# Super tokens summed in 32-column stationaries, four cell rows side by side, then folded

## Chip, core and metric

The kernel runs on one core of a Trainium2 chip. TensorE (PE in the profile, its weight loads PEld), VectorE (DVE), ScalarE (ACT), GpSimd (POOL) and the DMA queue of SyncE (SP) run side by side and wait for each other by semaphores. The metric is the device time of one execution in microseconds; 469.71 before, the median of 3 runs (469.58 to 469.73).

## What is computed

One block of a vision network over 4 images of 96 channels and 56 x 56 pixels, all in float32: super-token attention, then a mixture of four experts per pixel. Only the super tokens matter here. An image is cut into 7 x 7 cells of 64 pixels; each pixel has a softmax over the nine cells around its own.

```python
sf = xg.mean(axis=(3, 5))                                  # cell means
sf9 = unfold3(sf).reshape(B, C, 9, n).transpose(0, 3, 1, 2)
aff = softmax(einsum('bnpc,bnck->bnpk', pix, sf9) * scale) # pixel to 9 cells
aff_sum = fold3(aff.sum(2)...)                             # per cell
sft = einsum('bnpc,bnpk->bnck', pix, aff)
sft = fold3(sft...) / (aff_sum + 1e-12)                    # super tokens
qkv = einsum('oc,bchw->bohw', qkv_w, sft)                  # attention over 49 cells
...                                                        # projection, back to the pixels
t = t + sum over experts of gate * w2(gelu(w1(layernorm(t))))
```

## The kernel before

Images are numbered 0 to 3. An image is 25 tiles of 128 pixels (two cells each, ordered by cell); seven cells, a row of the grid, are three and a half tiles. The mixture of an image runs in 25 slots (`SLOTS`), each a unit of four tiles with one expert. In slot i PE runs `first_layer(i + 2)` (L1451, L1457), the bias product `second_bias(i)` (L1434), which waits until DVE has added the slot before (`sum_done`), and `second_layer(i)` (L1481 with hh, L1486 with hl; L1473 in a few slots with float32). ACT forms the Gelu (L778) and its float16 copy hh (L786), DVE the rest hl (`low_part`, L1112), the sum over the experts (`add_expert`, L1128), and the normalisation of the coming units (`normalise`, L1023). POOL splits the normalised tokens (`tokens_low`, L548).

The attention of image b + 1 is laid between these products: the table `EARLY` gives a slot and a half (0 ahead of `first_layer`, 1 ahead of `second_layer`) to each step, here (3, 1), (4, 0), (4, 1) and (5, 0) to the four quarters of the super-token sum `SFT`. A side step's result lies in the bank `SIDE` and is read by the engine in `READER`. Image 0 runs ahead of all slots, in the order of the list `first`, with five banks in turn (`ROTATE`); `FILL` gives a number of idle products (`keep_busy`, L1493) behind some of its steps.

The super-token sum: DVE (`scale_affinities`, L260) writes the scaled affinities of a tile into 81 columns, one for each cell of the padded 9 x 9 grid, 27 of them (three rows of nine, K9) not zero, and half a tile apart where a tile lies in two grid rows. PE (`sum_super`, L1309) adds 25 products of 81 stationary and 102 moving columns (96 channels, 4 gate logits, and two columns for the sums), all into one group of 81 partitions. DVE divides (`super_normalised`, L938 to L941), PE turns the result back (L1327), ACT copies it (L700), and the queries follow (L1333, read by DVE at L948), then the scores (L1343, two groups of 64 partitions, four products each, read at L957). Beside this ACT and POOL split the affinities into two float16 parts (L688, `affinities_low` L533), which PE transposes in image 0 (L1320).

In image 0 the weights are also prepared. DVE forms the low parts of the second bias and weights in `split_weights` (b_low and w_lo, L1084), POOL subtracts a row from the first weights (L592), ACT writes the scaled w2_f (`scale_weights`). DVE takes the statistics of image 2's tokens (L872) in the gaps.

Of the kernel before, what the change touches and what calls it, by code (L numbers as in the profile page):

```python
# [16 lines left out]
G = H // SP  # L17
# [42 lines left out]
CELL_COPIES, LOGIT_COPIES = 40, 4  # L60

# [70 lines left out]
def constants():  # L132
# [15 lines left out]
    return (table.astype(np.float32), row.astype(np.float32), cells.astype(np.float32), near.astype(np.float32))  # L148


def build(nc, x, xtok, table, inner, cells, near, wqkv, wproj, bproj, projx, gate_w, gate_b, w1, b1, w2, b2, out):

    with ExitStack() as ctx:
# [46 lines left out]
        affr = sb("affr", [PT, PAIRS * (TR * NP + 2 * GP)])  # L200
# [48 lines left out]
        def super_weight(t):  # L249
            return affr[:, t * NP:(t + 1) * NP]  # L250

        def scale_affinities(engine, k0, k1):

            wide = affr[:].rearrange("p (k q) -> p k q", k=PAIRS)[:, :, 0:TR * NP].rearrange("p k (j n) -> p k j n", j=TR)
# [18 lines left out]
            tab_in small_in gatew_in weights_in w1_in near_in cells_in xa_in0 xa_in1 xa_in2 xa_in3  # L273
# [14 lines left out]
        READER = {"SF": "act", "CEN": "act", "LOG": "dve", "SFT": "dve", "AFT": "act", "SUPT": "act", "QKV": "dve",  # L288
# [5 lines left out]
                 + [(0, "SFT", 0), (0, "SUPT", 0), (0, "AFT", 0), (0, "QKV", 0), (0, "AFT", 1), (0, "SCO", 0),  # L294
# [43 lines left out]
        def read_at(b, slot, half):  # L338
# [5 lines left out]
                (0, "SFT", 0): 5, (0, "AFT", 0): 1, (0, "AFT", 1): 1, (0, "PRT", 0): 5, (0, "HET", 0): 1, (0, "PRO", 1): 6, (0, "PIX", 3): 2, (1, "SF", 3): 3,  # L344
# [99 lines left out]
        def _(sp):  # L444
# [8 lines left out]
            load_channels(0)  # L453
            load_tokens(1)
# [9 lines left out]
            sp.wait_ge(S["w_hi"], 4)  # L464
# [154 lines left out]
        def _(act):  # L619
# [175 lines left out]
            scale_weights()  # L795
# [57 lines left out]
        def _(dve):  # L853
# [71 lines left out]
            def affinities_scaled(b):  # L925
                dve.wait_ge(S["scale_ready"], 2 * b + 2)
                dve.wait_ge(S["side_done"], number[(b - 1, "SFT", 0)] + 1)
# [7 lines left out]

            def super_normalised(b):
                bank = opened((b, "SFT", 0))
# [137 lines left out]
            def split_first_weights():  # L1075
                dve.wait_ge(S["w_hi"], 4)
# [3 lines left out]
            def split_weights():  # L1080
                dve.wait_ge(S["w_hi"], 2)
                for hi, lo, src in ((b2_hl[0:1, :], b2_low[:], b2_st[:]),
                                    (w2_hi[:].rearrange("p a c -> p (a c)"), w2_lo[:].rearrange("p a c -> p (a c)"), w2_st)):
                    dve.scalar_tensor_tensor(out=lo, in0=src, scalar=WS, in1=hi, op0=ALU.mult, op1=ALU.subtract  # L1084
                                             ).then_inc(S["weights_set"], 1)

            def side_read(v):
# [3 lines left out]
                elif kind == "SFT":  # L1091
                    super_normalised(b)
# [156 lines left out]
        def _(pe):  # L1249
# [51 lines left out]
            def sum_super(b, part, parts):  # L1301
                v = (b, "SFT", 0)
                if part == 0:
                    bank(v)
                for t in share(T, part, parts):
                    if t in HALF_T:
                        pe.wait_ge(S["affr_ready"], 2 * b + HALF_T.index(t) + 1)
                    n = tokens_of(t)
                    ins = pe.matmul(place(v)[0:NP, 0:XC], super_weight(t)[0:n, :], xt[0:n, b, t, :], start=(t == 0),  # L1309
                                    stop=(t == T - 1), skip_group_check=True)  # L1310
                if part == parts - 1:
                    ins.then_inc(S["side_done"], 1)
# [11 lines left out]
            def turn_super_back(b):  # L1324
                pe.wait_ge(S["side_dve"], reads_up_to((b, "SFT", 0)))
# [67 lines left out]
            def side(v, part=0, parts=1):  # L1393
# [7 lines left out]
                elif kind == "SFT":  # L1401
                    sum_super(b, part, parts)
# [184 lines left out]
```

## Time and profile before

The page of the profiled execution gives these numbers.

| what | before |
|---|---|
| median of 3 runs | 469.71 us |
| profiled execution | span 467.6 us |
| PE busy, PEld busy | 457.2 us (98%), 330.4 us (71%) |
| DVE, ACT, POOL busy | 406.7 (87%), 340.1 (73%), 155.5 us (33%) |
| granted TensorE clock | 1.000 |
| longest group on DVE | L1112, 91 x 1773 ns |
| the super-token products L1309 | 200 records of 250 ns (median), 2 to a product |

A record of PE lasts longer than the distance to the next, since products are pipelined: how long a stretch takes is read from the starts. A float32 product shows as two records. The last product or load ahead of a wait tells who was waited for in brackets.

### The profile page before, as it was taken

The numbers are of one execution on the slowest core, as the hardware profiler recorded it, in microseconds if no ns is written. First come the engines' busy times: TensorE is split into PE (matmuls) and PEld (weight loads), VectorE is DVE, ScalarE is ACT, GpSimd is POOL, SyncE is SP. The second block draws the span as 40 slices with busy tenths as digits, with TensorE's granted clock in tenths as the row PEclk, the third lists the DMA queues.
The fourth block names the chain that finished last, engine by engine and source line by source line (L and its number), as shares of the span: only waits on it lengthen the run. The fifth ranks groups of instructions, "written<-read, shape, count | busy, mean of one in ns | idle before, by whom it ended". The sixth has DMA issues, their size and how long they took to land.

```text
span 467.6 us, 14037 instructions
## 1 busy us (share of the span) xinstructions
PE 457.2 (98%) x5742; PEld 330.4 (71%) x5742; DVE 406.7 (87%) x1094; ACT 340.1 (73%) x323; POOL 155.5 (33%) x297
## 2 busy tenths in 40 slices
PE   9899999999999999999999999999999999999996
PEld 5778766776777876776787876766666656666665
DVE  6687899879899989988899898978999888998886
ACT  1035348787978768778877768778978877999983
POOL 4153137530350882140360742140370840111100
PEclk9999999999999999999999999999999999999999
DMA  8749029053210246034200241025200322342100
GB/s 244 226 156 236 21 33 172 19 94 63 46 32 4 53 53 140 18 70 87 46 18 18 55 52 37 18 55 103 43 21 19 55 50 37 41 64 52 28 18 21
DMA packets 65324, 30.63 MB, mean 66 GB/s; under 512 B 63230, under 2 KB 63366, under 8 KB 64869
## 3 DMA queue, kind: packets, MB, share of 16 engines
q1 hardware_dynamic: 64146, 27.45, 28.7%
q10 hardware_dynamic: 1114, 2.29, 1.5%
q8 instruction: 45, 0.74, 0.7%
q14 instruction: 19, 0.16, 0.1%
HBM read 12.33 MB, written 4.82 MB: 37 GB/s over the span
## 4 chain that ended last, share of the span: by engine, by line
PE 70%; DVE 17%; ACT 5%; issue 4%; POOL 3%; DMA 1%; SPq 0%; DVEq 0%; ACTq 0%; POOLq 0%
PE ps L1451 20%; PE ps L1481 18%; PE ps L1486 8%; PE ps L1457 5%; DVE xt L1128 3%; PE ps L1309 3%; PE ps L1294 3%; DVE hl L1112 3%; PE ps L1271 3%; ACT h L778 3%; PE ps L1473 2%; PE ps L1389 2%; DMA xt<-xtok 1%; DVE xs L1023 1%; DVE st L997 1%
## 5 line engine op out<-in xcount | busy, mean ns | idle before, releaser
L778 ACT ACTIVATE h<-ps 128x1536 f32<-128x1536 f32 (+1 forms) x100 | 142.4, 1425 | 56.0 <-PE ps L1457 55.6
L1112 DVE TENSOR_TENSOR hl<-h,hh 128x1536 f16<-128x1536 f32 (+1 forms) x91 | 160.9, 1773 | 7.2 <-issue 6.9
L786 ACT CAST hh<-h 128x1536 f16<-128x1536 f32 (+1 forms) x91 | 133.3, 1465 | 2.9
L1128 DVE SCALAR_TENSOR_TENSOR xt<-ps,gl,xt 128x96 f32<-128x96 f32 (+1 forms) x400 | 99.8, 309 | 22.6 <-PE ps L1486 17.5
L548 POOL TENSOR_TENSOR x<-xs,x 128x384 f16<-128x384 f32 (+1 forms) x28 | 35.2, 1256 | 217.8 <-ACT x L743 217.8
L1481 PE MATMUL ps<-w_hi,hh 128*128 128x96 f16 x1092 | 104.5, 207 | 0.0
L1481 PE MATMUL ps<-w_lo,hh 128*128 128x96 f16 x1092 | 103.8, 206 | 0.0
L1481 PEld LDWEIGHTS ps<-w_hi,hh 128*128 128x128 f16 x1092 | 92.7, 98 | 11.0 <-issue 7.2
L1481 PEld LDWEIGHTS ps<-w_lo,hh 128*128 128x128 f16 x1092 | 94.1, 98 | 0.0
L1451 PE MATMUL ps<-xhl,w_b 128*128 128x512 f16 (+1 forms) x336 | 85.9, 352 | 0.0
L1451 PE MATMUL ps<-xhl,w_a 128*128 128x512 f16 (+1 forms) x336 | 85.7, 353 | 0.0
L1486 PE MATMUL ps<-w_hi,hl 128*128 128x96 f16 x1092 | 61.4, 206 | 0.2
L1451 PEld LDWEIGHTS ps<-xhl,w_b 128*128 128x128 f16 x336 | 33.5, 106 | 29.3
L1486 PEld LDWEIGHTS ps<-w_hi,hl 128*128 128x128 f16 x1092 | 51.1, 98 | 1.8 <-DVE hl L1112 1.8
L1457 PE MATMUL ps<-xhl,w_c 32*128 32x512 f16 (+1 forms) x336 | 40.8, 358 | 0.0
L1451 PEld LDWEIGHTS ps<-xhl,w_a 128*128 128x128 f16 x336 | 28.4, 104 | 12.0 <-issue 0.9
L1457 PEld LDWEIGHTS ps<-xhl,w_c 32*128 32x128 f16 x336 | 10.9, 91 | 35.9 <-issue 34.8
L1434 PE MATMUL ps<-b_hl,ones 32*128 32x384 f16 x100 | 33.2, 332 | 1.9 <-DVE xt L1128 1.6
L1294 PEld LDWEIGHTS ps<-sfw,xch 103*128 103x128 f32 (+1 forms) x224 | 27.8, 179 | 4.6 <-issue 2.5
L1294 PE MATMUL ps<-sfw,xch 103*128 103x124 f32 (+3 forms) x224 | 30.0, 264 | 0.1
L1271 PEld LDWEIGHTS ps<-cellw,xt 128*96 128x96 f32 (+1 forms) x200 | 23.0, 163 | 5.1 <-issue 1.8
L1023 DVE TENSOR_SCALAR xs<-xt,rstd,mr 128x95 f32<-128x95 f32 x92 | 26.3, 345 | 0.0
(169 smaller groups left out, 557.0 us busy)
## 6 DMA issues: line engine op xcount, KB each, us to landing
xch<-x SPq DMA_DIRECT2D x4, 1176.0 KB, 10.5
out<-xt SPq DMA_DIRECT2D x24, 192.0 KB, 2.3
xt<-xtok SPq DMA_DIRECT2D x4, 663.0 KB, 12.0
xt<-xtok SPq DMA_DIRECT2D x4, 612.0 KB, 9.3
h<-w ACTq DMA_DIRECT2D x2, 570.0 KB
h<-w ACTq DMA_DIRECT2D x1, 576.0 KB
xhl<-x SPq DMA_TRANSPOSE x28, 3.7
wqkv_sb<-wqkv ACTq DMA_DIRECT2D x1, 228.0 KB
```

The source lines that it names most:

```text
L548: pool.tensor_tensor(x16[:, rows, :, C:128], xs[:, rows, :].rearrange("p t (k c) -> p t k c", k=3), x16[:, rows, 0, 0:C].rearrange("p t (k ...
L778: act.activation(h32[:, i % 3, :, 0:width(i)], z, ACT.Gelu, scale=1.0 / WS).then_inc(S["h_ready"], 1)
L786: act.copy(hh[:, i % 3, :, 0:width(i)], h32[:, i % 3, :, 0:width(i)]).then_inc(S["hh_ready"], 1)
L1112: dve.tensor_tensor(hl[:, i % 2, :, 0:n], h32[:, i % 3, :, 0:n], hh[:, i % 3, :, 0:n], ALU.subtract).then_inc(S["hl_ready"], 1)
L1128: ins = dve.scalar_tensor_tensor(out=xt[0:n, b, t, 0:C], in0=ps[0:n, sum_bank(i), j * C:(j + 1) * C], scalar=gl[0:n, b % 2, t, e:e + 1], i ...
L1271: ins = pe.matmul(place(v)[0:C, 2 * j:2 * j + 2 * copies].rearrange("p (r c) -> p r c", c=2), xt[0:n, b, t, 0:C], cellw[0:n, t, :].unsquee ...
L1294: ins = pe.matmul(place(v)[p0:p1, at:at + copies * NLOG].rearrange("p (r n) -> p r n", n=NLOG), xch[:, t * PT + p0:t * PT + p1], sfw[:, r, ...
L1434: pe.matmul(y, ones16[0:ZONE, :], bias, start=True, stop=False, skip_group_check=True)
L1451: pe.matmul(ps[:, CH * (i % 2) + c, k * m:(k + 1) * m], ww[:, w0:w0 + 128], xhl[:, at, 0:last, part, 0:min(m, PT)], start=(part == 0), sto ...
L1457: ins = pe.matmul(ps[:, CH * (i % 2) + c, k * m:(k + 1) * m], w1_c[rows, e + k, :], xhl[rows, at, 0:last, 2, 0:min(m, PT)], start=False, s ...
L1481: pe.matmul(y[:, j, :], hh[:, i % 3, c, n:n + PT], ww[:, e * CH + c, :], start=False, stop=False, skip_group_check=True)
L1486: ins = pe.matmul(y[:, j, :], hl[:, i % 2, c, n:n + PT], w2_hi[:, e * CH + c, :], start=False, stop=(j == TU - 1 and c == CH - 1), skip_gr ...
```

## The change

A cell row r of the grid has its own 32 columns now: its 27 affinities per pixel and five zeros. A row touches four tiles, `super_tile(r, j)`, so it is four products of 32 stationary and 102 moving columns; where a tile lies in two rows, each row has its own copy with zeros for the other's pixels. The four rows of a call write 32 partitions each of one bank, row r at 32 (r mod 4): `sum_super(b, 0)` has rows 0 to 3, 16 products, `sum_super(b, 1)` rows 4 to 6, 12 products, with the row changing fastest. DVE copies each call's result out of PSUM (`super_partial`), and `fold_super` (new kind `FLD`) multiplies the two copies by a constant 0/1 matrix that puts the 27 columns of each row at their places in the 81: two products. `super_normalised` then reads the fold's bank. The matrix is loaded by SP between the channels of image 0 and the tokens of image 1.

In image 0 the two calls and the fold stand in `first`, so the banks behind them turn by two; 8, 2 and 4 idle products stand behind them instead of 5. DVE copies the first call between the scaling and the affinities of the second half; w_lo moves behind `super_normalised`; the statistics of image 2 ahead of the queries move behind them (8 and 17 tiles instead of 6, 6 and 13). ACT's `scale_weights` moves behind the first Gelu table. In the slots the two calls have (3, 1) and (4, 1), the fold (5, 0).

```diff
-        affr = sb("affr", [PT, PAIRS * (TR * NP + 2 * GP)])
+        affr = sb("affr", [PT, PAIRS * ROW_PARTS * 2, ZONE])
+        parts_sb = sb("parts_sb", [128, 2, XC])
+        fold_sb = sb("fold_sb", [128, 2, NP])
...
-            for p0, p1, last, j0, j1, at in ((0, PT, k1, 0, 3, 0), (0, PT, lower, 4, TR, GP), (0, CELL, k1, 3, 4, 0),
-                                             (CELL, PT, lower, 3, 4, GP)):
-                ins = engine.tensor_tensor(wide[p0:p1, k0:last, j0:j1, at:at + K9], narrow[p0:p1, k0:last, j0:j1, :],
+            for p0, p1, last, j0, j1, at in ((0, PT, k1, 0, 3, 0), (0, PT, lower, 4, TR, 5), (0, CELL, k1, 3, 4, 3),
+                                             (CELL, PT, lower, 3, 4, 4)):
+                ins = engine.tensor_tensor(wide[p0:p1, k0:last, at:at + j1 - j0, :], narrow[p0:p1, k0:last, j0:j1, :],
...
-        EARLY = {(3, 1): (1, "SFT", 0, 0, 4), (4, 0): (1, "SFT", 0, 1, 4), (4, 1): (1, "SFT", 0, 2, 4),
-                 (5, 0): (1, "SFT", 0, 3, 4), (5, 1): (1, "SUPT", 0), (6, 0): (1, "QKV", 0), (6, 1): (1, "SCO", 0),
+        EARLY = {(3, 1): (1, "SFT", 0), (4, 1): (1, "SFT", 1), (5, 0): (1, "FLD", 0), (5, 1): (1, "SUPT", 0), (6, 0): (1, "QKV", 0), (6, 1): (1, "SCO", 0),
...
+            sp.dma_start(fold_sb[:].rearrange("p f n -> p (f n)"), fold).then_inc(S["fold_in"], 16)
             load_tokens(1)
...
-            sp.wait_ge(S["w_hi"], 4)
+            sp.wait_ge(S["w_hi"], 3)
...
             affinities_high(0)
-            scale_weights()
             super_turned(0)
...
             act.activation(scrap[:, 5:6], scrap[:, 0:1], ACT.Gelu)
+            scale_weights()
...
+            def super_partial(b, k):
+                bank = opened((b, "SFT", k))
+                rows = ZONE * len(super_rows(k))
+                dve.tensor_copy(parts_sb[0:rows, k, :], bank[0:rows, 0:XC]).then_inc(S["side_dve"], 1)
...
             affinities_scaled_first(1)
+            super_partial(0, 0)
             first_weights(1)
-            split_weights()
+            split_second_bias()
+            super_partial(0, 1)
             super_normalised(0)
+            split_second_weights()
             dve.wait_ge(S["pool_set"], 4)
-            statistics(2, 0, 6)
             queries(0)
-            statistics(2, 6, 12)
+            statistics(2, 0, 8)
             shift_scores(0)
-            statistics(2, 12, T)
+            statistics(2, 8, T)
...
-            def sum_super(b, part, parts):
...
-                    ins = pe.matmul(place(v)[0:NP, 0:XC], super_weight(t)[0:n, :], xt[0:n, b, t, :], start=(t == 0),
-                                    stop=(t == T - 1), skip_group_check=True)
...
+            def sum_super(b, k):
+                o = bank((b, "SFT", k))
+                pe.wait_ge(S["affr_ready"], 2 * b + k + 1)
+                for j in range(ROW_PARTS):
+                    for r in super_rows(k):
+                        g = r % 4 * ZONE
+                        ins = pe.matmul(o[g:g + ZONE, 0:XC], affr[:, r * ROW_PARTS + j, :], xt[:, b, super_tile(r, j), :],
+                                        start=(j == 0), stop=(j == ROW_PARTS - 1), skip_group_check=True)
+                ins.then_inc(S["side_done"], 1)
+
+            def fold_super(b):
+                pe.wait_ge(S["side_dve"], reads_up_to((b, "SFT", 1)))
...
+                for k in range(2):
+                    rows = ZONE * len(super_rows(k))
+                    ins = pe.matmul(o[0:NP, 0:XC], fold_sb[0:rows, k, :], parts_sb[0:rows, k, :], start=(k == 0),
+                                    stop=(k == 1))
+                ins.then_inc(S["side_done"], 1)
```

DVE in image 0, from the last scaling of the affinities (affr) to the statistics (st), before:

```order
L260 TENSOR_TENSOR affr<-aff,affs 64x27
L933 TENSOR_TENSOR affn<-aff,affs 128x297 [waits scale_ready]
L1084 SCALAR_TENSOR_TENSOR b_low<-b_st,b_hl 1x384 [waits w_hi]
L1084 SCALAR_TENSOR_TENSOR w_lo<-h,w_hi 128x1152
L938 TENSOR_SCALAR srec<-ps 81x1 [waits side_done]
L939 TENSOR_SCALAR srec<-ps 81x1
L940 RECIPROCAL srec<-srec 81x1 [waits attn_step]
L941 TENSOR_SCALAR sftT<-ps,srec 81x96 [waits attn_step]
L872 BN_STATS st<-xt 128x6 [waits xa_in2,cell_ready,pool_set]
```

and now, up to the first product of the queries (qm):

```order
L274 TENSOR_TENSOR affr<-aff,affs 64x27
L953 COPY parts_sb<-ps 128x102 [waits side_done]
L947 TENSOR_TENSOR affn<-aff,affs 128x297 [waits scale_ready]
L1101 SCALAR_TENSOR_TENSOR b_low<-b_st,b_hl 1x384 [waits w_hi]
L953 COPY parts_sb<-ps 96x102 [waits side_done]
L957 TENSOR_SCALAR srec<-ps 81x1 [waits side_done]
L958 TENSOR_SCALAR srec<-ps 81x1
L959 RECIPROCAL srec<-srec 81x1 [waits attn_step]
L960 TENSOR_SCALAR sftT<-ps,srec 81x96 [waits attn_step]
L1105 SCALAR_TENSOR_TENSOR w_lo<-h,w_hi 128x1152
L967 TENSOR_TENSOR qm<-ps,tab 128x4x49 [waits side_done,pool_set]
```

The first copy stands ahead of affn, the second ahead of the division, and w_lo behind it, next to the queries.

PE at the turn from slot 4 to slot 5, before:

```order
L1486 MATMUL ps<-w_hi,hl 128x96 x12
L1309 MATMUL ps<-xt,affr 81x102 x7
L1451 MATMUL ps<-xhl,w_a 128x512 x3
L1451 MATMUL ps<-xhl,w_b 128x512 x3
L1457 MATMUL ps<-xhl,w_c 128x512 x3
L1434 MATMUL ps<-b_hl,ones 128x384
L1327 MATMUL ps<-tab,sftT 96x81
```

and now:

```order
L1522 MATMUL ps<-w_hi,hl 128x96 x12
L1344 MATMUL ps<-parts_sb,fold_sb 81x102 x2
L1487 MATMUL ps<-xhl,w_a 128x512 x3
L1487 MATMUL ps<-xhl,w_b 128x512 x3
L1493 MATMUL ps<-xhl,w_c 128x512 x3
L1470 MATMUL ps<-b_hl,ones 128x384
L1361 MATMUL ps<-tab,sftT 96x81
```

Seven products of the sum have given way to the two of the fold; the other 18 of the 25 have become two calls ahead of the second layers of slots 3 and 4.

DVE in slots 3 and 4 (hl is the low part, xs the normalisation, xt the sum over experts), before:

```order
L1112 TENSOR_TENSOR hl<-h,hh 128x1536 [waits y_done,hh_ready,h_ready] x2
L1023 TENSOR_SCALAR xs<-xt,rstd,mr 128x95 [waits xs_ready,norm_ready]
L1023 TENSOR_SCALAR xs<-xt,rstd,mr 128x95 x3
L1128 SCALAR_TENSOR_TENSOR xt<-ps,gl,xt 128x96 [waits sum_done,y_done]
L1128 SCALAR_TENSOR_TENSOR xt<-ps,gl,xt 128x96 x3
L1112 TENSOR_TENSOR hl<-h,hh 128x1536 [waits y_done,hh_ready,h_ready]
```

and now:

```order
L1136 TENSOR_TENSOR hl<-h,hh 128x1536 [waits y_done,hh_ready,h_ready] x2
L953 COPY parts_sb<-ps 128x102 [waits side_done]
L1042 TENSOR_SCALAR xs<-xt,rstd,mr 128x95 [waits xs_ready,norm_ready]
L1042 TENSOR_SCALAR xs<-xt,rstd,mr 128x95 x3
L1152 SCALAR_TENSOR_TENSOR xt<-ps,gl,xt 128x96 [waits sum_done,y_done]
L1152 SCALAR_TENSOR_TENSOR xt<-ps,gl,xt 128x96 x3
L1136 TENSOR_TENSOR hl<-h,hh 128x1536 [waits y_done,hh_ready,h_ready]
L953 COPY parts_sb<-ps 96x102 [waits side_done]
```

A copy out of PSUM stands between the low part and the normalisation in each of the two slots.

## Rows read from the trace of the kernel before

**Rows 1.** Busy by window: length, busy of each engine (instructions), clock, DMA share, GB/s.

```profile
48.90:71.30 22.40, 22.40 (x177) 15.65 (x176) 20.51 (x91) 7.98 (x14) 6.10 (x12) 1.00 0.15 22
71.30:87.60 16.30, 15.77 (x145) 11.35 (x144) 15.14 (x39) 13.42 (x12) 12.39 (x29) 1.00 0.67 120
183.60:194.10 10.50, 10.49 (x126) 7.11 (x124) 10.45 (x24) 6.70 (x5) 1.33 (x1) 1.00 0.24 37
194.10:211.70 17.60, 17.60 (x237) 12.93 (x234) 13.99 (x36) 14.84 (x15) 5.30 (x5) 1.00 0.38 74
```

**Rows 2.** Timeline of PE, slots 3 to 5: start, length, line, tiles, records.

```profile
191.40 1.25 PE L1309 MATMUL ps<-xt,affr 128*81 128x102 f32 x12
192.49 0.81 PE L1451 MATMUL ps<-xhl,w_a 128*128 128x512 f16 x3
...
194.07 0.33 PE L1434 MATMUL ps<-b_hl,ones 32*128 32x384 f16 x1
194.33 1.28 PE L1309 MATMUL ps<-xt,affr 128*81 128x102 f32 x12
195.45 0.20 PE L1481 MATMUL ps<-w_hi,hh 128*128 128x96 f16 x1
...
196.98 1.58 PE L1309 MATMUL ps<-xt,affr 128*81 128x102 f32 x14
198.49 0.39 PE L1451 MATMUL ps<-xhl,w_a 128*128 128x512 f16 x1
```

**Rows 3.** Timeline of DVE, slots 3 to 6, with the wait ahead in brackets.

```profile
193.03 0.98 DVE L1128 SCALAR_TENSOR_TENSOR xt<-ps,gl,xt 128x96 f32<-128x96 f32 x4
...
195.60 1.03 DVE L1023 TENSOR_SCALAR xs<-xt,rstd,mr 128x95 f32<-128x95 f32 x4
197.18 0.99 DVE L1128 SCALAR_TENSOR_TENSOR xt<-ps,gl,xt 128x96 f32<-128x96 f32 x4 [0.55 <-PE ps L1486]
...
203.80 0.25 DVE L950 COPY kk<-ps 128x98 f32<-128x98 f32 x1
```

**Rows 4.** Timeline of PE: 32-column products; the scores in two short windows.

```profile
45.56 1.39 PE L1373 MATMUL ps<-wproj_sb,aoT 97*32 97x100 f32 x14
...
39.00 0.43 PE L1343 MATMUL ps<-kk,qm 128*64 128x49 f32 x4
...
39.27 0.44 PE L1343 MATMUL ps<-kk,qm 128*64 128x49 f32 x8
```

**Rows 5.** Timeline of POOL in slot 5, and of DVE in slot 3 of image 0.

```profile
198.15 0.92 POOL L548 TENSOR_TENSOR x<-xs,x 128x384 f16<-128x384 f32 x1 [9.28 <-ACT x L743]
...
84.59 2.05 DVE L1023 TENSOR_SCALAR xs<-xt,rstd,mr 128x95 f32<-128x95 f32 x4
```

**Rows 6.** Timeline of DVE in image 0, ahead of the slots.

```profile
32.39 0.47 DVE L933 TENSOR_TENSOR affn<-aff,affs 128x297 f32<-128x297 f32 x1
...
33.24 1.34 DVE L1084 SCALAR_TENSOR_TENSOR w_lo<-h,w_hi 128x1152 f16<-128x1152 f32 x1
34.76 0.15 DVE L938 TENSOR_SCALAR srec<-ps 81x1 f32<-81x1 f32 x1 [0.18 <-PE ps L1309]
...
35.51 1.04 DVE L872 BATCH_NORM_STATS2 st<-xt 128x6 f32<-128x96 f32 x6
37.89 0.63 DVE L948 TENSOR_TENSOR qm<-ps,tab 128x196 f32<-128x196 f32 x2 [1.34 <-PE ps L1335]
...
39.98 0.36 DVE L957 TENSOR_REDUCE peak<-ps 128x4 f32<-128x196 f32 x1 [0.17 <-PE ps L1343]
```

**Rows 7.** POOL in image 0, all of L533 (ns min/median/max), and PE's transposes.

```profile
33.72 2.16 POOL L533 TENSOR_TENSOR aff<-affn,aff 128x675 f16<-128x675 f32 x1 [4.09 <-ACT aff L688]
35.83 3.44 POOL L592 TENSOR_TENSOR h<-h 95x1536 f32<-95x1536 f32 x1
...
L533 POOL TENSOR_TENSOR aff<-affn,aff x4: 1426/1429/2158, 33.7 to 313.3; 128x675 f16<-128x675 f32 x4
...
35.98 0.56 PE L1320 MATMUL ps<-ident,aff 128*96 128x128 f16 x7
```

More of the change, by code:

```diff
@@ L60 @@
 CELL_COPIES, LOGIT_COPIES = 40, 4
+ROW_PARTS = 4
 NORMAL = {3: 3, 4: 4, 8: 5, 10: 6}
@@ L147, in constants, with build @@
     near = np.tile(np.concatenate([near, np.zeros((G, E))], axis=1), (1, G))
-    return (table.astype(np.float32), row.astype(np.float32), cells.astype(np.float32), near.astype(np.float32))
-def build(nc, x, xtok, table, inner, cells, near, wqkv, wproj, bproj, projx, gate_w, gate_b, w1, b1, w2, b2, out):
+    fold = np.zeros((128, 2, NP))
+    for r in range(G):
+        for k in range(K9):
+            fold[r % 4 * ZONE + k, r // 4, (r + k // GP) * GP + k % GP] = 1.0
+    return (table.astype(np.float32), row.astype(np.float32), cells.astype(np.float32), near.astype(np.float32),
+            fold.reshape(128, 2 * NP).astype(np.float32))
+def build(nc, x, xtok, table, inner, cells, near, fold, wqkv, wproj, bproj, projx, gate_w, gate_b, w1, b1, w2, b2, out):
     with ExitStack() as ctx:
@@ L247, in build, with super_rows, super_tile @@
         hl = sb("hl", [128, 2, CH, UT], F16)
-        def super_weight(t):
-            return affr[:, t * NP:(t + 1) * NP]
+        def super_rows(k):
+            return range(4 * k, min(G, 4 * k + 4))
+        def super_tile(r, j):
+            return r * TR // 2 + j
         def scale_affinities(engine, k0, k1):
-            wide = affr[:].rearrange("p (k q) -> p k q", k=PAIRS)[:, :, 0:TR * NP].rearrange("p k (j n) -> p k j n", j=TR)
+            wide = affr[:, :, 0:K9].rearrange("p (k s) n -> p k s n", k=PAIRS)
             narrow = aff[:].rearrange("p (k j) n -> p k j n", k=PAIRS)
@@ L1075, in split_first_weights, with split_second_bias, split_second_weights @@
             def split_first_weights():
-                dve.wait_ge(S["w_hi"], 4)
+                dve.wait_ge(S["w_hi"], 3)
                 dve.scalar_tensor_tensor(out=w1_b[0:C, :], in0=w1_st, scalar=WS, in1=w1_a[0:C, :], op0=ALU.mult,
                                          op1=ALU.subtract).then_inc(S["weights_set"], 1)
-            def split_weights():
+            def split_second_bias():
                 dve.wait_ge(S["w_hi"], 2)
[L1082 to L1085, printed above, removed]
+                dve.scalar_tensor_tensor(out=b2_low[:], in0=b2_st[:], scalar=WS, in1=b2_hl[0:1, :], op0=ALU.mult,
+                                         op1=ALU.subtract).then_inc(S["weights_set"], 1)
+            def split_second_weights():
+                dve.scalar_tensor_tensor(out=w2_lo[:].rearrange("p a c -> p (a c)"), in0=w2_st, scalar=WS,
+                                         in1=w2_hi[:].rearrange("p a c -> p (a c)"), op0=ALU.mult, op1=ALU.subtract
+                                         ).then_inc(S["weights_set"], 1)
             def side_read(v):
@@ L1091, in side_read @@
                 elif kind == "SFT":
+                    super_partial(b, k)
+                elif kind == "FLD":
                     super_normalised(b)
@@ L1299, in logits @@
                     ins.then_inc(S["side_done"], 1)
-            def sum_super(b, part, parts):
[L1302 to L1308, printed above, removed]
-                    ins = pe.matmul(place(v)[0:NP, 0:XC], super_weight(t)[0:n, :], xt[0:n, b, t, :], start=(t == 0),
-                                    stop=(t == T - 1), skip_group_check=True)
-                if part == parts - 1:
-                    ins.then_inc(S["side_done"], 1)
+            def sum_super(b, k):
[9 more added lines that the diff above has]
+                pe.wait_ge(S["side_dve"], reads_up_to((b, "SFT", 1)))
+                if b == 0:
+                    pe.wait_ge(S["fold_in"], 16)
+                o = bank((b, "FLD", 0))
+                for k in range(2):
[3 more added lines that the diff above has]
+                ins.then_inc(S["side_done"], 1)
             def turn_affinities(b, k):
@@ L1324, in turn_super_back @@
             def turn_super_back(b):
-                pe.wait_ge(S["side_dve"], reads_up_to((b, "SFT", 0)))
+                pe.wait_ge(S["side_dve"], reads_up_to((b, "FLD", 0)))
                 o = bank((b, "SUPT", 0))
@@ L1401, in side @@
                 elif kind == "SFT":
-                    sum_super(b, part, parts)
+                    sum_super(b, k)
+                elif kind == "FLD":
+                    fold_super(b)
                 elif kind == "AFT":
@@ L1550, in lay @@
         return np.ascontiguousarray(np.asarray(a))
-    table, inner, cells, near = constants()
+    table, inner, cells, near, fold = constants()
     wqkv = np.asarray(L0_conv_qkv_w).reshape(HEADS, 3, HD, C).transpose(3, 1, 0, 2)
@@ L1568 @@
         "near": near,
+        "fold": fold,
         "wqkv": lay(wqkv),
```

12 lines of the change are left out of this document (6 added, 6 removed).

## Prediction

> **What bounds the kernel now.** I read the busy time by stretch first, since PE's mean share says nothing of a single stage. The main loop runs 25 slots per image, and the work of this change for image b+1 stands in slots 3 to 5 of image b. In the window 183.60 to 194.10 (from slot 1 to the bias product of slot 4, with the sums of image 2) DVE is busy 10.45 of 10.50 us, and PE too; from 194.10 to 211.70 PE is busy 17.60 of 17.60 and DVE only 13.99 [rows 1]. So what PE saves before 194.1 only lets it wait for DVE, and what it saves after that moves everything behind it, with 3.6 us of idle DVE to give way. The same stretch with the sums of image 1, 71.30 to 87.60, has DVE 15.14 of 16.30 with ACT 13.42, and 48.90 to 71.30 has DVE 20.51 of 22.40: a DVE chain too [rows 1]. The chain of waits puts PE at all of these places, because it follows a busy PE backwards and does not ask what else was full. The granted clock is 1.00, its upper level of 2.4 GHz, in every one of these windows [rows 1].
>
> The border is a place in the code: the bias product of slot 4 (L1434 at 194.07) waits for the DVE sum of slot 3, which runs from 193.03 [rows 2, 3]. Behind it stand the third and the fourth quarter of the old sum: 194.33 to 195.45, 1.12 us, and 196.98 to 198.49, 1.51 us. Ahead of it stands the second, 191.40 to 192.49, 1.09 us [rows 2]; the first lasts as long.
>
> **The new sums on PE.** A 32-column stationary with 100 moving float32 columns is in the trace: 14 records in 1.39 us, and a record lasts 0.25, so a record each 0.088 us in one column group [rows 4]. That is what the 81-column ones take: narrow stationaries gain nothing by themselves. Side by side is bounded by the score products of 64 columns: in one group four records begin within 0.21 us (0.43 less a record of 0.22), and when the second group has joined, eight begin within 0.22 us [rows 4]. Two groups thus run at full rate beside each other. That three or four do, no row shows; I take it, as the two show no loss. Then the first call (16 products, four groups) and the second (12 products, three groups) both have 8 records in a group: 7 steps of 0.088 are 0.62, and entering and leaving another tile shape costs 0.1 each (the fourth quarter has only two records more than the third, of 64 rows, and lasts 0.39 us longer, where 0.18 were due) [rows 2]. So 0.8 us a call; from above 2.3 us if the groups run one after another (24 x 0.088 + 0.2). The fold is 4 records of the old shape, 0.4 us.
>
> **Images 1 to 3.** Slot 3: the call stands ahead of the border, so its saving is lost; but DVE gets a copy of 128x102 from PSUM between its subtraction and its normalisation. The nearest row is the copy kk of 128x98, 0.25 us [rows 3]. It lies on the full DVE: +0.25. Slot 4: 0.8 instead of 1.12, -0.32. Its copy on DVE is covered by the 0.55 us that DVE waits at 197.18 [rows 3]. Slot 5: 0.4 instead of 1.51, -1.11. The fold's wait costs nothing: its copy is done some 0.8 us before PE ends slot 4's products. Together -1.2 an image.
>
> One collision takes some of it back. The first layer of slot 6 loses the quarter ahead of it (1.09) and a shorter call (0.3), so ACT's cast, and POOL's subtraction that follows it at 198.15 (0.92 us) [rows 5], come about 1.4 us earlier, near 196.75; DVE's normalisation of 195.60, 1.03 us long [rows 3], is pushed by two copies to 196.1 to 197.1. Beside a POOL instruction of two inputs the same four DVE instructions took 2.05 instead of 1.03 us [rows 5]. Which comes first is within 0.1 us. Price 0 to 0.6 each; I take 0.4 for image 1, where POOL is the busier, and 0.2 for images 2 and 3: -0.8, -1.0, -1.0. Sum -2.8.
>
> **The prologue (image 0).** The weights of the second half are ready at 32.39. Before, DVE then formed affn, b_low and w_lo, and its wait for the sum was only 0.18 (L938 at 34.76) [rows 6]. Now: copy of the first call to 32.64; affn 0.25 later, and with it ACT's casts and POOL's subtraction L533; the second call runs 32.4 to 33.3 on PE; second copy after b_low, 33.5 to 33.75; fold 33.8 to 34.4; normalisation 34.4, whose next instruction can start 0.75 later (34.76 to 35.51) [rows 6], at 35.2, and the super tokens are turned back right after. The transposes of the affinities (35.98) wait for L533, which ran from 33.72 for 2.16 us [rows 7]. It is 1.43 in the three other images; here w_lo lay beside it. With w_lo moved behind the normalisation L533 runs 33.97 to 35.40, and the transposes come at 35.5: -0.5. Of this 0.2 goes where 8 statistics (0.17 each) instead of 6 stand between the queries and the scores, for which DVE waited only 0.17 [rows 6]. So -0.3, and behind 48.9 the DVE chain carries it on.
>
> The moved w_lo is the doubtful edit. Its cover is DVE's wait of 1.34 us ahead of the queries at 37.89 [rows 6]. It is ready at 35.2, while L533 is still reading, and right behind L533 POOL has L592, 3.44 us [rows 7]. The 0.7 us that L533 lost beside w_lo say that one of the two waits for the other. The Trainium skill, SBUF — State Buffer, Who interferes with whom, states this as a lock for whole instructions: a DVE instruction with two SBUF inputs and a GpSimd one that reads SBUF exclude each other, and the one that starts first blocks the other; by that rule the sum above stands if w_lo starts ahead of L592, and is 2.7 us worse if L592 does (the second rival); the trace agrees with the lock.
>
> At nothing: the load of the fold matrix (83 KB) ahead of image 1's tokens, since DVE waits on logits and not on those tokens before its first softmax; the smaller memset, which ended ahead of a wait for tokens; scale_weights, moved to ACT's idle time behind 49.7 and needed only by the first second layer; the 9 more filler products, which fit in PE's waits. SP now waits for three instead of four ACT weights, the same instruction as before. If one of these covers were gone it would cost its length, 0.3 to 1.2 us.
>
> **Sum.** -2.8 - 0.3 = -3.1. The profiled execution took 467.6, the median of the runs 469.71, so 2.1 us lie outside the span and are not touched: 469.7 - 3.1 = 466.6, a span of 464.5. With calls of 0.7 and no collision it is 465.2; with calls of 1.1 and all collisions 467.9.
>
> **Rivals.**
> *w_lo behind L592.* L592 then holds DVE to 38.8, w_lo ends at 40.1, the queries come 2.2 us later than before, the scores 2.4: 2.7 us against the forecast, 469.3. For it: 0.2 us of margin in a chain of six estimates. Against: w_lo waits already when L533 ends.
> *The groups run one after another.* Then the first call takes 3.0 where 2.2 stood ahead of the border, +0.6 after the small wait at it; the second 2.3 instead of 1.12, +1.2; the fold -1.1: +0.7 an image, 2.1 in all. In the prologue the super tokens come 1 us late and w_lo surely falls behind L592: +2.4. 474.2, slower. It decides from the point at which the second call lasts 1.12 + 1.11 - 0.25 = 2.0 us, a record each 0.075 us in place of 0.03. Against: the eight records in 0.22 [rows 4].
> *Nothing is kept.* The saving after the border is lost to collisions of DVE and POOL and to ACT, and the three copies stay: +0.75 - 0.3, 470.2. Against: 3.6 us of idle DVE [rows 1].
> *All is kept.* If the chain of waits were right, all four quarters counted: 4.84 - 2.0 = 2.8 an image, 460.9. Against: the full DVE ahead of the border.
>
> **How the numbers follow.** Forecast 0.52, w_lo 0.22, one after another 0.10, nothing kept 0.12, all kept 0.04. A difference below 0.2% (0.94 us, the bound at 468.8 and 470.6) can't be told from no change. Faster: forecast and all kept 0.56, and 0.10 of the cases near 469.3 to 470.2, where their own spread and partial forms reach below 468.8: 0.66. Same: 0.20 of these. Slower: one after another, and the upper tail of nothing kept: 0.14. The range goes from the forecast's lower end, 465.2, over w_lo's case to the middle of nothing kept, 470.2; some 0.2 lie outside. The forecast alone is 465.2 to 467.9.
>
> **What would show it.** The calls near 0.8 us from their first record to the next line; the bias of slot 4 still waiting for DVE and by 0.25 later relative to slot 1; from slot 5 on a gain of about 1 us an image; L533 at 1.43; w_lo starting between L533 and L592. I am wrong if L592 ends before w_lo starts, if a call lasts near 2 us, if DVE's normalisation in slot 4 takes 2 us in every image, or if the granted clock falls while PE waits in the prologue.

## The result, and the profile after

| | before | after |
|---|---|---|
| median of 4 runs | 469.72 us (469.58 to 470.10) | 466.37 us (465.23 to 466.78) |
| ratio, 95% interval | | 0.9926 [0.9914, 0.9937] |
| profiled execution, span | 467.6 us | 464.0 us |
| PE, PEld busy | 457.2, 330.4 us | 448.3, 319.8 us |
| DVE, ACT, POOL busy | 406.7, 340.1, 155.5 us | 407.3, 339.8, 156.2 us |

The forecast was 466.6. In a second comparison, on another chip, the same kernel took 467.14 (466.60 to 467.57, ratio 0.9942 [0.9930, 0.9955]); why it spreads more than the kernel before, as far as the runs show it, is told with the experiments.

Where the 3.6 us of the two spans lie is read from the starts of the bias products (L1434 before, L1470 now), since every slot has one:

| sums of | place | before | after | difference | that step |
|---|---|---|---|---|---|
| image 0 | first slot of all | 67.53 | 67.09 | -0.44 | prologue -0.44 |
| image 1 | slot 4 | 87.60 | 87.29 | -0.31 | +0.13 |
| | slot 5 | 93.43 | 91.94 | -1.49 | -1.18 |
| | slot 6 | 98.08 | 97.08 | -1.00 | +0.49 |
| image 2 | slot 4 | 194.07 | 193.20 | -0.87 | +0.17 |
| | slot 5 | 199.90 | 197.62 | -2.28 | -1.41 |
| image 3 | slot 4 | 300.27 | 298.14 | -2.13 | +0.17 |
| | slot 5 | 306.11 | 302.56 | -3.55 | -1.42 |
| | last slot of all | 462.05 | 458.47 | -3.58 | |

Between these places the difference stays the same to a few hundredths. So the prologue gave 0.44, image 1 0.56, image 2 1.28 and image 3 1.27.

Busy time of the two stretches that answer to [rows 1] (from slot 1 to the bias product of slot 4, and from there as far as before):

```profile
182.57:193.23 10.66, 9.33 (x134) 5.59 (x132) 10.61 (x25) 8.01 (x6) 1.33 (x1) 1.00 0.36 36
193.23:209.42 16.19, 16.19 (x236) 11.58 (x236) 14.01 (x37) 13.54 (x15) 5.32 (x5) 1.00 0.51 73
```

Ahead of the border DVE is as full as before (10.61 of 10.66), and PE has become idle by 1.33: its saving is lost there. Behind it PE is full again, in a stretch that is 1.41 shorter. PE's timeline of the same slots, the answer to [rows 2]:

```profile
187.71 0.91 PE L1333 MATMUL ps<-xt,affr 128*32 128x102 f32 x32
...
193.20 0.33 PE L1470 MATMUL ps<-b_hl,ones 32*128 32x384 f16 x1 [1.32 <-DVE xt L1152]
193.46 0.90 PE L1333 MATMUL ps<-xt,affr 128*32 128x102 f32 x24
194.29 0.22 PE L1517 MATMUL ps<-w_hi,hh 128*128 128x96 f16 x1
...
195.83 0.55 PE L1344 MATMUL ps<-parts_sb,fold_sb 128*81 128x102 f32 x4
196.22 0.81 PE L1487 MATMUL ps<-xhl,w_a 128*128 128x512 f16 x3
```

The second call takes 0.83 (193.46 to 194.29) where a quarter took 1.12, the fold 0.39 where the last one took 1.51, and the bias product waits 1.32 for DVE's sum. DVE beside it, image 2 first, then image 1:

```profile
191.04 0.25 DVE L953 COPY parts_sb<-ps 128x102 f32<-128x102 f32 x1
191.21 1.03 DVE L1042 TENSOR_SCALAR xs<-xt,rstd,mr 128x95 f32<-128x95 f32 x4
...
194.90 1.02 DVE L1042 TENSOR_SCALAR xs<-xt,rstd,mr 128x95 f32<-128x95 f32 x4
...
89.00 1.99 DVE L1042 TENSOR_SCALAR xs<-xt,rstd,mr 128x95 f32<-128x95 f32 x4
```

and POOL, image 1 first:

```profile
89.13 1.10 POOL L562 TENSOR_TENSOR x<-xs,x 128x384 f16<-128x384 f32 x1 [3.10 <-ACT x L757]
...
195.75 0.95 POOL L562 TENSOR_TENSOR x<-xs,x 128x384 f16<-128x384 f32 x1 [7.92 <-ACT x L757]
```

The copy moves what follows by 0.17 (191.04 to 191.21), less than its length. In image 1 POOL's subtraction falls into the normalisation, which takes 1.99 instead of 1.02; in image 2 it comes when three of the four instructions are done, and costs nothing.

In the prologue, in the order DVE, POOL, PE:

```profile
35.12 1.46 DVE L1105 SCALAR_TENSOR_TENSOR w_lo<-h,w_hi 128x1152 f16<-128x1152 f32 x1
37.48 0.63 DVE L967 TENSOR_TENSOR qm<-ps,tab 128x196 f32<-128x196 f32 x2 [0.90 <-PE ps L1369]
```

```profile
33.94 1.42 POOL L547 TENSOR_TENSOR aff<-affn,aff 128x675 f16<-128x675 f32 x1 [2.53 <-ACT aff L702]
35.33 4.54 POOL L606 TENSOR_TENSOR h<-h 95x1536 f32<-95x1536 f32 x1
```

```profile
35.47 0.56 PE L1354 MATMUL ps<-ident,aff 128*96 128x128 f16 x7
```

POOL's low part of the affinities (L533 before, L547 now) is down from 2.16 to 1.42, the transposes come 0.51 and the queries 0.41 earlier than in [rows 6, 7]. Of the 0.44 that is left at the first slot, 0.08 is only an earlier start of this run, as the last scaling of the affinities shows (before, then now):

```profile
31.56 0.80 DVE L260 TENSOR_TENSOR affr<-aff,affs 128x162 f32<-128x162 f32 x4
31.48 0.80 DVE L274 TENSOR_TENSOR affr<-aff,affs 128x162 f32<-128x162 f32 x4
```

Counted from this start, the first bias product comes after 35.61 instead of 35.97; in the nine traces of this text with the new prologue as it stands, the difference is 0.27 to 0.36, and 0.32 or more in eight of them.

In the changed kernel w_lo starts 0.21 ahead of L606 (L592 before), which now takes 1.10 longer; nobody waits for that.

### The profile page after: what moved, and what is told of

It is laid out like the page before. It is cut to its first block, busy times and chain, and to the rows that moved or that the text cites. A ratio compares the mean times of both kernels' runs of the same rounds, so it can differ in the third digit from the quotient of the medians.

```text
span 464.0 us, 14152 instructions
## 1 busy us (share of the span) xinstructions
PE 448.3 (97%) x5791; PEld 319.8 (69%) x5791; DVE 407.3 (88%) x1102; ACT 339.8 (73%) x323; POOL 156.2 (34%) x297
## 4 chain that ended last, share of the span: by engine, by line
PE 63%; DVE 21%; ACT 6%; issue 5%; POOL 3%; DMA 1%; SPq 0%; DVEq 0%; ACTq 0%; POOLq 0%
PE ps L1487 19%; PE ps L1517 17%; PE ps L1522 8%; PE ps L1493 4%; DVE xt L1152 4%; DVE hl L1136 4%; ACT h L792 3%; PE ps L1320 3%; PE ps L1297 3%; PE ps L1509 2%; DVE xs L1042 2%; PE ps L1423 2%; ACT hh L800 1%; DMA xt<-xtok 1%; DVE st L1016 1%
## 5 line engine op out<-in xcount | busy, mean ns | idle before, releaser
L562 POOL TENSOR_TENSOR x<-xs,x 128x384 f16<-128x384 f32 (+1 forms) x28 | 35.4, 1263 | 213.6 <-ACT x L757 213.6
L1470 PE MATMUL ps<-b_hl,ones 32*128 32x384 f16 x100 | 33.2, 332 | 6.0 <-DVE xt L1152 5.8
L1042 DVE TENSOR_SCALAR xs<-xt,rstd,mr 128x95 f32<-128x95 f32 x92 | 27.3, 355 | 0.0
L1529 PE MATMUL ps<-ones 128*128 128x384 f16 x130 | 26.0, 340 | 1.0 <-POOL ones L535 1.0
```

Of the source, the lines that this page charges most:

```text
L562: pool.tensor_tensor(x16[:, rows, :, C:128], xs[:, rows, :].rearrange("p t (k c) -> p t k c", k=3), x16[:, rows, 0, 0:C].rearrange("p t (k ...
L1042: ins = dve.tensor_scalar(xs[:, t, 0:C - 1], xt[:, b, t, 0:C - 1], rstd2[:, t:t + 1], mr[:, t:t + 1], ALU.mult, ALU.add)
L1470: pe.matmul(y, ones16[0:ZONE, :], bias, start=True, stop=False, skip_group_check=True)
```

## The experiments

All times are medians, beside the kernel before on the same chip (469.6 to 469.8 in each set). "Changed kernel" is the one of the diff; it gave 466.37 and 467.14.

**The changed kernel again.**

> The changed kernel once more, as the measure for its variants. Its four runs had spans of 463.0 to 464.7 us, where those of before lie within 0.5. If the spread comes from w_lo and L606 (0.21 us between their starts in the trace), there are two levels some 2.7 us apart; if not, single times stay within 465.2 to 466.8 and the trace shows w_lo starting ahead of L606 again.

467.14; w_lo starts at 35.45, 0.21 ahead of L606 at 35.66, so that race is not the cause of the spread. The five runs have a mean granted clock of 1.000 (466.60) and of 0.995 or 0.996 (467.01 to 467.57). A cause of a part of it came into sight in the next traces.

**Work added ahead of the border, and behind it.** In `sum_super`, for images 1 to 3:

```diff
-                for j in range(ROW_PARTS):
-                    for r in super_rows(k):
+                for _ in range(2 if b > 0 and k == 0 else 1):   # k == 1 in the second kernel
+                    for j in range(ROW_PARTS):
+                        for r in super_rows(k):
...
```

> The 16 products of the first call run twice in images 1 to 3 (the second time writes the same sums again): about 0.85 us more of PE in slot 3 of each image, ahead of the bias product of slot 4. Theory (DVE is the bound ahead of that product; PE waits 2.04 us there in image 1 and 1.32 in image 2): nothing is lost, 466.4 within 0.3. In image 1 even 0.4 may be won, 466.0, as ACT's cast and POOL's L562 come 0.85 later and DVE's normalisation then starts ahead of them. Rival (a busy PE is the bound everywhere, as the chain of waits has it): 3 x 0.85 more, 468.9.

465.76 (465.70 to 465.99): with 0.7 us more of PE in each image it is faster. Image 1 alone wins: its bias products stand 0.20 later than in the changed kernel up to slot 4, since this run started later, and 0.50 earlier from slot 6 on (0.22 won at slot 5, 0.48 at slot 6). Images 2 and 3 add nothing, up to a drift of 0.1 over all later slots. DVE's normalisation of image 1 now stands ahead of POOL's subtraction:

```profile
89.20 1.03 DVE L1042 TENSOR_SCALAR xs<-xt,rstd,mr 128x95 f32<-128x95 f32 x4
90.03 0.97 POOL L562 TENSOR_TENSOR x<-xs,x 128x384 f16<-128x384 f32 x1 [3.80 <-ACT x L757]
```

The border and the collision are both shown, and the collision had cost image 1 0.70.

> The 12 products of the second call run twice in images 1 to 3: about 0.8 us more of PE in slot 4, behind the bias product. Theory (PE is the bound behind it): images 2 and 3 lose 0.75 each; image 1 only some 0.4, as PE waits 0.49 there for the turned super tokens: +1.9, 468.3. Rival (what limits is the DVE chain behind the bias product too): under 0.5 in all, 466.8.

469.78 (468.09 to 470.50): 2.6 slower than the changed kernel beside it. In images 2 and 3 the call is 0.71 longer and the bias product of slot 5 0.70 and 0.71 later; a further 0.32 and 0.31 are lost at slot 6, because the copy pushes DVE's normalisation into POOL's subtraction (1.89 instead of 1.02 in both images). So a length of PE behind the border is paid in full, ahead of it not at all. Image 1 lost 1.57 instead of 0.4, and the windows of this trace say why; the wait ahead of them is PE's timeline at the bias product of slot 4 of image 0:

```profile
84.00:88.00 4.00, 1.96 (x24) 0.83 (x25) 4.00 (x11) 3.88 (x3) 1.96 (x3) 1.00 0.00 0
88.00:92.00 4.00, 4.00 (x73) 3.70 (x65) 2.15 (x6) 2.32 (x4) 1.31 (x2) 0.57 0.24 63
92.00:96.00 4.00, 4.00 (x62) 2.88 (x58) 3.31 (x9) 1.36 (x2) 0.00 (x0) 1.00 0.52 90
```

```profile
87.31 0.33 PE L1472 MATMUL ps<-b_hl,ones 32*128 32x384 f16 x1 [2.04 <-DVE xt L1152]
```

PE had stood idle for 2.04 us, and the granted clock fell to its lower level, 1.2 GHz, for some 3.4 us (0.57 over the whole window). The changed kernel has the same wait of 2.04 at 87.29; its two profiled runs kept 1.00, other runs of it did not. By kernels (the experiments behind this one included):

| kernel | idle ahead of that product | runs with a mean clock under 0.997 |
|---|---|---|
| before | 0.53 | 0 of 50 |
| one group after another, first call twice, second call ahead | 0.91, 1.34, 1.21 | 0 of 13 |
| changed kernel (both comparisons) | 2.04 | 5 of 9 |
| second call twice | 2.04 | 6 of 10 |
| copies on ACT | 1.87 | 3 of 4 |

In one kernel and on one chip the runs with the lower mean clock are 1.4 us longer (second call twice: 470.10 against 468.68) and 1.1 (copies on ACT: 466.58 against 465.53). In the changed kernel itself it is 0.8 in the first comparison (466.78 against a mean of 465.99) and 0.65 in the second (a mean of 467.25 against 466.60). So the clock accounts for some 0.7 us of its spread; the four runs that kept it still lie between 465.23 and 466.60, and of that the traces show only some 0.3 to 0.4, in when and how fast the prologue runs. The fall behind this wait stands in the traces of three variants (second call twice, copies on ACT, w_lo ahead of the second copy), while the two of the changed kernel and that of w_lo behind three statistics, with the same wait, kept the clock there. No run of the changed kernel that lost it has a trace here.

**One column group after another** (images 1 to 3).

```diff
-                for j in range(ROW_PARTS):
-                    for r in super_rows(k):
+                order = [(r, j) for j in range(ROW_PARTS) for r in super_rows(k)]
+                for r, j in (sorted(order) if b > 0 else order):
```

> In images 1 to 3 the four products of one row follow each other, instead of the row changing fastest: the same products, one column group after another. Theory (the call is short because the groups run side by side): a record each 0.088 us, the first call 2.9 us instead of 0.9, the second 2.2 instead of 0.84. Of the first, 2.0 us of wait hide all in image 1 and 1.3 in images 2 and 3; so about +0.9 in image 1 and +2.0 in images 2 and 3: 471.3. Rival (32-column products are short by themselves, in whatever order): no change, 466.4.

467.98. The calls, from PE's timeline of this kernel:

```profile
187.91 2.04 PE L1333 MATMUL ps<-xt,affr 128*32 128x102 f32 x32
...
193.40 0.33 PE L1470 MATMUL ps<-b_hl,ones 32*128 32x384 f16 x1 [0.19 <-DVE xt L1152]
193.66 1.65 PE L1333 MATMUL ps<-xt,affr 128*32 128x102 f32 x24
```

Each call is longer by 1.13 and 0.75, not by 2.0 and 1.36: the next group begins while the last records of the one before still run (193.66, 194.04, 194.42 are the first starts of the three), so even in this order about half is hidden. The first call's 1.13 went into the wait at the border, which shrank from 1.32 to 0.19; the second call's came out in full in images 2 and 3, 0.75 and 0.76. In image 1 the copy came later, the collision was gone and the 0.7 that it cost were won back.

**Where w_lo stands.** First back ahead of the second copy:

```diff
             split_second_bias()
+            split_second_weights()
             super_partial(0, 1)
             super_normalised(0)
-            split_second_weights()
```

> In the changed kernel w_lo goes back to where it stood, ahead of the division in image 0 (here ahead of the second copy). Theory: w_lo (1.34 to 1.46 us) starts at 33.46 and the copy, the fold and the division come 1.4 later; POOL's L547 takes 2.16 again instead of 1.42; the super tokens are turned back near 36.5 instead of 35.25, the queries come at 38.6 instead of 37.48: +1.1, 467.6 to 468.2. Rival (a place that costs nothing, as the wait of 0.67 for the fold and that of 0.90 for the queries would hide it): no change.

468.07. L547 takes 2.15 again, the division comes at 35.89 (34.38 in the changed kernel), the queries at 39.39, 1.9 later, and not 1.1: PE had waited 1.27 for the copy, and between 34.4 and 37.9 the granted clock was at its lower level. This traced run is the slowest of the five (468.87); it lost the clock a second time behind the 2.04 ahead of the bias product of slot 4. The median is in the range expected.

Then three statistics ahead of it, so that POOL is first:

```diff
             super_normalised(0)
-            split_second_weights()
             dve.wait_ge(S["pool_set"], 4)
+            statistics(2, 0, 3)
+            split_second_weights()
             queries(0)
-            statistics(2, 0, 8)
+            statistics(2, 3, 8)
```

> In the changed kernel three of the eight statistics stand ahead of w_lo in image 0, so that it would start at 35.6, behind POOL's L606 (35.33) instead of 0.21 ahead of it. Theory (the one that starts first holds the other off): L606 runs 3.44, w_lo starts at 38.8 and ends at 40.1, the queries come at 40.1 instead of 37.48, and three statistics less behind them give 0.3 back: +2.4, 468.8 to 469.5. Rival (both go on side by side, each slower): w_lo some 2.5 long, queries at 38.1, +0.4.

471.10 (469.89 to 471.55). DVE, POOL and PE in this kernel, and its windows:

```profile
36.26 4.25 DVE L1105 SCALAR_TENSOR_TENSOR w_lo<-h,w_hi 128x1152 f16<-128x1152 f32 x1
40.43 0.62 DVE L967 TENSOR_TENSOR qm<-ps,tab 128x196 f32<-128x196 f32 x2
```

```profile
35.86 3.44 POOL L606 TENSOR_TENSOR h<-h 95x1536 f32<-95x1536 f32 x1
```

```profile
41.43 1.55 PE L1378 MATMUL ps<-kk,qm 128*64 128x49 f32 x16 [2.30 <-DVE vT L970]
```

```profile
36.00:40.00 4.00, 3.13 (x33) 2.59 (x32) 4.00 (x4) 2.00 (x3) 3.29 (x1) 1.00 1.06 281
40.00:48.00 8.00, 6.57 (x51) 5.40 (x52) 5.62 (x29) 3.27 (x5) 0.00 (x0) 0.57 0.61 197
```

L606 started 0.40 ahead of w_lo and kept its 3.44; w_lo was held until 39.30, L606's end, and then needed the rest, 1.2. So one holds the other off for a whole instruction, and who starts first wins. The Trainium skill, SBUF — State Buffer, Who interferes with whom, states that lock; this trace agrees. Sharing is refuted (w_lo would have ended by about 39). The queries come 2.95 later, of which 0.5 is the run's own later start (the first copy stands at 32.85 instead of 32.31): 2.4, as expected. But then PE waited 2.30 for the scores, the clock fell again (0.57 from 40 to 48), and the first slot stands 5.3 later.

And the moves of the prologue alone, in the kernel before, with its old sums:

```diff
-            split_weights()
+            split_second_bias()
             super_normalised(0)
+            split_second_weights()
             dve.wait_ge(S["pool_set"], 4)
-            statistics(2, 0, 6)
             queries(0)
-            statistics(2, 6, 12)
+            statistics(2, 0, 8)
```

> The kernel before with DVE's moves in image 0 alone (w_lo behind the division, the statistics behind the queries, 8 and 17), with the old sums. Theory: the old sum ends at 34.58, so the division stays at 34.76 and w_lo can start only at 35.5; L533 is 1.43 again and ends at 35.15, L592 starts at 35.2 and holds w_lo off to 38.7; queries at 40.1 instead of 37.89: +2.0, 471.7. The move is then worth something only with the shorter sum. Rival (the move is good by itself): L533 shorter and the statistics moved, -0.3 to -0.5, 469.3.

472.80, slower than before by 3.0 (ratio 1.0064 [1.0050, 1.0078]). L533 is 1.43, but L592 starts at 35.08, w_lo at 35.49 and takes 4.24; PE waits 1.69 for the scores and the clock drops. With the old sum these moves cost 3, because the division comes 0.4 later than in the changed kernel (34.74 against 34.38) and L592 starts ahead of w_lo.

**The second call ahead of the border,** between `first_layer(6)` and `second_bias(4)`:

```diff
+                w = side_at(b, slot, 1)
+                if w and w[0][1:] == ("SFT", 1):
+                    side(*w)
                 second_bias(i)
...
```

> In the changed kernel the second call stands ahead of the bias product of slot 4, in the wait for DVE, instead of behind it; its copy stays where it was. Theory: PE saves 0.84 behind that product, but then waits for the turned super tokens, since DVE's low part, copy, normalisation, sum and division behind it take 4.45 and PE's work 3.89: -0.4 in images 2 and 3, nothing in image 1, where it waits 0.49 there already: -0.8, 465.6 to 466.3, and a shorter gap of PE in image 1. Rival (PE is the bound behind the border to the end): -0.84 each, -2.5, 464.2.

465.99 (465.60 to 466.29), every run at a clock of 1.000. Behind the border PE gains 0.70 in image 2, and gives 0.47 back at the turned super tokens, here in PE's timeline:

```profile
197.71 0.25 PE L1361 MATMUL ps<-tab,sftT 81*96 81x81 f32 x1 [0.42 <-DVE sftT L960]
```

So behind the border DVE is the next bound: of 0.7 an image only 0.23 was left.

**The copies on ACT** (`super_partial` moved from DVE's block to ACT's, behind `hidden_high`, for images 1 to 3).

> In the changed kernel ACT makes the two copies of images 1 to 3, behind its cast of the slot, instead of DVE. Theory: ACT waits 1.34 us there, so they cost it nothing; DVE reaches the sum of slot 3 by 0.17 earlier in each image, and in image 1 DVE's normalisation of slot 4 starts at 88.65, ahead of POOL's L562, so that the 0.48 lost there come back: -1.0, 465.4 to 466.0. Rival (the copies lie on no path): no change from the changed kernel's 466.1 to 467.1.

466.48. Each image won 0.16 to 0.18 at the border, as the copy's 0.17 says. The collision of image 1 did not go: DVE's normalisation began at 88.82 and still took 1.79, since POOL's L562 came at 89.62. In this trace the clock fell too, after a wait of 1.87 (image 1 lost 0.7 in all); the one run of four that kept it took 465.53, which is in the range expected, but so do single runs of the changed kernel.

**DVE's normalisations put later.** The second call ahead of the border, the copies on ACT (the second one between `hidden_full` and `hidden_high`), and in DVE's loop:

```diff
                 if first and READER[first[1]] == "dve":
                     side_read(first)
+                    if first[1] == "FLD":
+                        normalise(b, own_unit(b, 4))
...
-                if b + 1 < B and own_unit(b, slot) is not None:
+                if b + 1 < B and own_unit(b, slot) is not None and slot != 4:
```

> On the changed kernel, together: the second call in PE's wait ahead of the bias of slot 4, both copies on ACT, and DVE's normalisation of slot 4 behind the division in slot 5. Theory: nothing of DVE's is late for PE behind the border any more, so the whole second call (0.84) and the copy at the border (0.17) are won in images 2 and 3, about 0.95 each, and 1.5 in image 1: -3.4, 463.0. Rival (DVE stays the bound, as in the second call's move alone, which won 0.25 an image): -1.3, 465.2.

462.57 (461.94 to 462.78): -1.5 in image 1, -1.0 and -1.0 in images 2 and 3. Then also that of slot 3, behind the low part of slot 4:

```diff
-                if b + 1 < B and own_unit(b, slot) is not None and slot != 4:
+                if b + 1 < B and own_unit(b, slot) is not None and slot not in (3, 4):
                     normalise(b, own_unit(b, slot))
+                if b + 1 < B and slot == 4:
+                    normalise(b, own_unit(b, 3))
```

> As the one before, and the normalisation of slot 3 stands behind the low part of slot 4, so that DVE's sum of slot 3, for which the bias of slot 4 waits, comes 0.95 earlier. Theory: the border is gone, PE waits there for nothing in images 2 and 3, and DVE's sequence allows -1.1 an image; image 1, where that normalisation took 2.05 beside POOL, wins about 2: -4.2, 462.2 within 0.6. With no gap of PE near 2 us, the granted clock stays at 0.998 or more in every run. Rival (only the place of the wait moves): as the one before, within 0.3.

**461.31 us** (460.93 to 461.66), ratio to the kernel before 0.9824 [0.9810, 0.9837]: 5 us faster than the changed kernel, 8.3 than the one before, 0.3 below the range expected, and every run at 0.999 or 1.000. Image 1 gave 2.3, images 2 and 3 1.37 and 1.34: 0.55 ahead of the bias product of slot 4, where PE now waits for nothing, and 0.83 from the call that moved ahead of it. With that the prediction's rival in which all is kept, 460.9, is nearly reached: once DVE is out of the way, what PE saves ahead of the border counts too. The windows that answer to those above, and PE's waits that are left on these lines (in total, times, longest; the 1.1 stands at the last slot of image 2 and was there before):

```profile
181.00:190.34 9.34, 9.33 (x155) 5.88 (x152) 9.29 (x17) 6.83 (x7) 1.33 (x1) 1.00 0.14 30
190.34:204.99 14.65, 14.65 (x212) 10.62 (x209) 14.07 (x36) 13.32 (x16) 5.43 (x5) 1.00 0.49 79
```

```profile
PE ps L1484 <- DVE xt L1162: 1.1, 1, 1.1
...
PE ps L1375 <- DVE sftT L970: 0.3, 1, 0.3
```

In the changed kernel these two were:

```profile
PE ps L1470 <- DVE xt L1152: 5.8, 4, 2.0
...
PE ps L1361 <- DVE sftT L960: 0.8, 2, 0.5
```

Last, the same two moves of DVE in the kernel before:

> The kernel before, with its old sums, and DVE's two normalisations moved as in the kernel before this one. Theory: PE has no wait there to lose in images 2 and 3 (it reaches the bias of slot 4 just as DVE does) and 0.53 in image 1: at most -0.5, 469.2. What the last kernel won then needs both, the shorter sums on PE and the later normalisations on DVE. Rival (the order of the normalisations is worth it by itself): -2 or more, 467.6.

468.61, ratio 0.9976 [0.9966, 0.9985]: -0.9 in image 1, -0.1 in the others. More than expected in image 1, because the 0.53 in brackets is counted from the modelled end of the product ahead. By the starts PE stood still for 0.92 before: the last first-layer products start at 86.68, and the bias product, which here follows them at once (86.57 and 86.58), came at 87.60. The sums alone gave 3.4 and these moves alone 1.2; of the 8.3 of the best kernel the rest needs both, with the call moved into the wait and the copies on ACT. What each of the four moves is worth alone on the changed kernel was measured for the call and the copies, not for the two normalisations.

## Why the forecast came out, and where it did not

- **The border.** Held in full: the bias of slot 4 waits for DVE (1.32 and 2.04), added PE work ahead of it costs nothing, behind it all.
- **The lengths on PE.** Forecast 0.8 a call and 0.4 for the fold; 0.84, 0.83 and 0.39. Three and four column groups run side by side at full rate, as was taken from two.
- **The rival of groups one after another** was mis-priced: it took no overlap at all between groups, and the order that invites it still hides about half. Its 3.0 and 2.3 for the two calls would have been near 2.0 and 1.6, the second below the 2.0 from which it decides.
- **The copy on DVE.** Taken at its length, 0.25; it delays what follows by 0.17. Over three images that is most of the 0.3 by which the slots gave more than forecast.
- **The collision** was taken as 0.4, 0.2 and 0.2. It was 0.70 in image 1 and 0 in the others: the total, 0.8, came out by luck, as two errors that cancel. Which comes first decides, as the prediction says, and the second call twice shows it in images 2 and 3 (0.32 and 0.31). The sum of the slots, -2.8, came out as -3.1.
- **The prologue.** L533 and the transposes as forecast (1.42; -0.51). From the heads on 0.44 are kept, of which 0.08 is the run's start; by the nine traces it is 0.27 to 0.36, so the -0.3 held.
- **w_lo.** Forecast at 35.2 with L592 right behind; it was 35.12 and 35.33. The mechanism of the rival is shown, its price was too low: 469.3 forecast, 471.1 measured, because what PE waits for the scores then costs the clock as well.
- **The clock** is the step that failed. I looked for a falling clock in the prologue alone. The saving that is lost ahead of the border becomes a wait, in image 1 of 2.04 us, and the mean clock is lower in 5 of the 9 runs, which take some 0.7 us longer than the others beside them. Nothing of that was in the sum; the 0.3 that the slots gave beyond the forecast stands against it. So it is in part luck that the first median, with one such run in four, lies 0.2 from the forecast; the second, with four in five, is 467.14, and the middle of both about 466.8.
- **The inner range,** 465.2 to 467.9, does not quite follow from its terms: 0.1 less a call behind the border in three images and no collision give 465.5, and 0.3 more a call with collisions of 0.6 give 468.5. Nothing hung on it.

## What to carry to other kernels

When two engines are full in turn, a saving on one is worth what it saves behind the last place where it waits for the other; ahead of it, it only makes the wait longer, and here the longer wait could cost the clock as well. Find that place first, and then move work of the waited-for engine behind it: here the saving of 3.4 us became 8.3 when work that nobody waited for (two normalisations, two copies) was moved out of DVE's way and the second call into PE's wait. Of two instructions that lock each other out, look who starts first and by how much: here 0.2 us of lead decided over 2.4, and over about 4 with what the wait cost in clock.

## What was not expected of the hardware

- An idle PE of 1.87 to 2.30 us in the middle of a busy kernel was followed by 3.4 us and more at 1.2 GHz (0.57 over 4 us, and over 8 us behind the longest), in some runs and not in others of the same kernel; the PE waits of 0.53 to 1.34 at the same place were not. In the prologue it followed waits of 1.27 (with one of 1.21 shortly before), 1.69 and 2.30 in three variants, while one of 1.23 for the second half of the affinities, in the changed kernel's own trace, left the clock at 1.00. So the length of a single wait does not decide it here; what does is open.
- Useless products in such a wait made the kernel faster: 465.76 against 467.14. Of this 0.70 is the collision that they moved apart; all four runs kept the clock.
- Products of different column groups overlap even when a group's products are issued in one run: 12 products took 1.6 us in that order, 0.83 with the groups in turn.
